# Spilled activations in long runs, last rotary products two steps later, and all of w2 dequantized during fc1

**Trace summary.** The page is one execution under the profiler, slowest core; times in us unless marked ns, Lnnn a source line. Parts: engine busy times, 40 slices in busy tenths (PEclk is TensorE's granted clock), DMA queues, the critical chain, the costliest instruction groups (busy, mean ns, idle before and its releaser), DMA issues.

```text
span 972.3 us, 15484 instructions; the slowest of 8 cores (962.0 to 972.3 us)
## 1 busy us (share of the span) xinstructions
PE 890.2 (92%) x6494; PEld 447.7 (46%) x6494; DVE 441.7 (45%) x757; ACT 454.8 (47%) x573; POOL 78.6 (8%) x162
## 2 busy tenths in 40 slices
PE   1778988999999998877999999999999999999997
PEld 1455445454645464444444444344444444444443
DVE  3575777666666766566222221110043333423333
ACT  4763777887988887687333334333110000000000
POOL 1332211011001003200000000000000000000000
PEclk9999999999999999978999999999999999999999
DMA  9852979695757755421899999993844323341210
GB/s 233 215 122 70 246 206 228 185 223 156 240 185 194 219 185 181 122 90 37 240 274 284 254 233 211 259 266 109 239 155 160 141 95 121 142 147 59 76 55 32
DMA packets 87317, 167.44 MB, mean 172 GB/s; under 512 B 8160, under 2 KB 45168, under 8 KB 86128
## 3 DMA queue, kind: packets, MB, share of 16 engines
q1 hardware_dynamic: 74464, 148.03, 50.6%
q0 software_dynamic: 12784, 18.43, 10.3%
HBM read 130.31 MB, written 35.66 MB: 171 GB/s over the span
## 4 chain that ended last, share of the span: by engine, by line
PE 68%; DVE 10%; ACT 9%; DMA 8%; issue 2%; POOL 1%; SPq 1%; DVEq 0%; POOLq 0%
PE ps L1233 23%; PE ps L1195 21%; ACT pb L645 6%; PE ps L1212 6%; PE ps L1022 5%; DMA swp<-raw 5%; PE ps L981 4%; PE ps L1128 4%; PE ps L1147 4%; DMA xbuf<-x 2%; DMA w1t<-w_deq 2%; DVE raw L757 1%; DVE dqo L747 1%; POOL swp L531 1%; ACT xnb L606 1%
## 5 line engine op out<-in xcount | busy, mean ns | idle before, releaser
L645 ACT ACTIVATE pb<-ps,negub 128x1024 bf16<-128x1024 f32 (+1 forms) x320 | 295.2, 983 | 66.8 <-PE ps L1128 64.6
L1195 PE MATMUL ps<-xn,w1t 128*128 128x512 bf16 x1024 | 225.8, 381 | 3.0 <-DMA w1t<-w_deq 2.9
L1195 PEld LDWEIGHTS ps<-xn,w1t 128*128 128x128 bf16 x1024 | 99.8, 98 | 121.6 <-ACT yst L665 3.4
L665 ACT ACTIVATE yst<-ps,b 128x512 bf16<-128x512 f32 x128 | 87.2, 687 | 146.1 <-PE ps L1195 133.7
L671 ACT ACTIVATE tf<-tf 128x512 f32<-128x512 f32 x32 | 20.2, 630 | 257.8 <-DVE tf L951 257.8
L1022 PE MATMUL ps<-xn,wqk 128*128 128x512 bf16 x448 | 119.1, 385 | 2.1 <-DVE run L801 1.4
L1147 PE MATMUL ps<-v_tm,pb 128*128 128x65 bf16 x2176 | 101.7, 196 | 18.4 <-DVE o_all L890 9.9
L1147 PEld LDWEIGHTS ps<-v_tm,pb 128*128 128x128 bf16 x2176 | 88.4, 99 | 59.8 <-issue 32.3
L1233 PE MATMUL ps<-w2a,ybuf 128*128 128x512 bf16 x512 | 115.7, 379 | 0.0
L1128 PE MATMUL ps<-qk,qk 64*128 64x512 bf16 (+3 forms) x640 | 102.9, 366 | 12.4 <-ACT pb L645 9.8
L1233 PE MATMUL ps<-w2b,ybuf 128*128 128x512 bf16 x500 | 113.1, 379 | 0.0
(11 more groups left out here) (100 smaller groups left out, 578.3 us busy)
## 6 DMA issues: line engine op xcount, KB each, us to landing
dqi<-fc_q SPq DMA_DIRECT2D x64, 512.0 KB, 7.2
dqs<-fc_scales SPq DMA_DIRECT2D x64, 512.0 KB, 8.6
y_spill<-yst SPq DMA_DIRECT2D x32, 512.0 KB, 7.0
ybuf<-y_spill SPq DMA_DIRECT2D x7, 2048.0 KB, 9.1
w_deq<-dqo SPq DMA_DIRECT2D x40, 256.0 KB, 3.0
xbuf<-x SPq DMA_DIRECT2D x16, 512.0 KB, 7.1
w1t<-w_deq SPq DMA_DIRECT2D x32, 256.0 KB, 7.1
xt<-x SPq DMA_DIRECT2D x16, 512.0 KB, 4.0
```

The lines of the kernel that those rows point to most:

```text
L645: w.at(e.activation(fap(pbuf[n_done % 6], [[512, 2], [1, n]], offset=off), fap(ps[i], [[512, 2], [1, n]], offset=off), AF.Exp, bias=bias, ...
L665: w.at(e.activation(yst[f % 3][:, 512 * tg:512 * (tg + 1)], ring[n % 4], AF.Silu, bias=b1[:, f:f + 1]), s_fc1, n + 1).then_inc(s_silu, 1)
L1195: last = e.matmul(ring[n % 4], w1t[f % 4][:, 128 * fc:128 * (fc + 1)], xn[:, S * fc + 512 * tg:S * fc + 512 * (tg + 1)], start=(fc == 0), ...
```

**Old kernel.**

| what | us |
|---|---|
| timed runs, lowest / median / highest | 976.59 / 1049.97 / 1077.85 |
| profiled execution: its own time | 973.89 |
| its span on the slowest core | 972.3 |
| spans of the eight cores | 962.0 to 972.3 |

**Reference program.**

```python
xn = layernorm(x)                                    # x: 2048 x 1024 per core
q, k, v = xn @ Wq, xn @ Wk, xn @ Wv                  # 16 heads of 64
q, k = rope(q), rope(k)
s = softmax(causal(q @ k.T / 8)) @ v @ Wo
h = layernorm(xn) * ln_gamma + ln_beta
w1 = (fc1_q - 128) * fc1_scales                      # int32 codes, a scale per 128 rows and column
y = silu(h @ w1 + fc1_bias)                          # 2048 x 4096
w2 = (fc2_q - 128) * fc2_scales
g = silu(xn + 0.5 * (y @ w2 + fc2_bias))
out = x + s * g
```

**Modification.** Four edits. The spill buffer y_d is laid out by partition, so that a chunk's store writes one run of 4 KB per partition where it wrote eight runs of 512 B; the loads, which read one run of 16 KB per partition, now read 32 runs of 512 B, and the first of them is split in two. Attention dequantizes 32 pieces instead of 40; the 32 of w2 are all dequantized in fc1, five in four chunks, into their place. The products of the last head pair's rotary embedding are issued two steps later. The loads of Wo start three chunks later. Where `N_ATT - NFC` stands unchanged (the w2a loads, the wait for them), it is now 0.

```diff
--- before.py
+++ after.py
@@ -35,7 +35,7 @@
 VS = H * VW
 LEAD = 40.0
 LAST_FILL = 147
-N_ATT = 40
+N_ATT = 32
 
 
 class Waits:
@@ -182,7 +182,7 @@
                 self.sq_read[(m, j, tg)] = sq_use
                 if m == NP - 1:
                     if j == 1:
-                        self.due[s + 3].append(("rope7", tg, 0))
+                        self.due[s + 5].append(("rope7", tg, 0))
                 elif tg == 3:
                     sin = s + (4 if m == 5 else 5)
                     add = max(sin + 2, 20 * (m - 1))
@@ -243,7 +243,7 @@
     msk_d = nc.dram_tensor("cmask", [128, 128], F32, kind="ExternalInput")
     out_d = nc.dram_tensor("out", [S, D], F32, kind="ExternalOutput")
 
-    y_d = nc.dram_tensor("y_spill", [8 * 128, NFC * 256], BF16, kind="Internal")
+    y_d = nc.dram_tensor("y_spill", [128, NFC * S], BF16, kind="Internal")
     w1_d = nc.dram_tensor("w1_deq", [NFC * 128, D], BF16, kind="Internal")
     w2_d = nc.dram_tensor("w2_deq", [F, D], BF16, kind="Internal")
     g2_d = nc.dram_tensor("g2_row", [16, 128], F32, kind="Internal")
@@ -426,16 +426,15 @@
                 for k in (N_ATT - 1, N_ATT - 2, N_ATT - 3):
                     w.wait_ge(d_dqout[dq_set(k)], 16 * (k // 3 + 1))
 
+            def y_part(g, lo, hi):
+                e.dma_start(out=fap(ybuf[g % 3], [[256, hi - lo], [1, 256]], offset=256 * lo),
+                            in_=bass.AP(y_d, S * lo + 256 * g, [[NFC * S, 128], [S, hi - lo], [1, 256]])).then_inc(d_y[g % 3], 16)
+
             def load_y(g):
-                if g == 0:
-                    w.wait_ge(s_dq, n_jobs)
-                    w.wait_ge(d_yout[(NFC - 4) % 3], 16 * ((NFC - 4) // 3 + 1))
-                    e.dma_start(out=ybuf[0][:, 0:256 * (NFC - 3)], in_=y_d[0:128, 0:256 * (NFC - 3)]).then_inc(d_y[0], 16)
-                    return
                 w.wait_ge(*((s_fc1, 4 * NFC) if g < 3 else (s_fc2, 4 * (g - 2))))
                 for f in (NFC - 1, NFC - 2, NFC - 3):
                     w.wait_ge(d_yout[f % 3], 16 * (f // 3 + 1))
-                e.dma_start(out=ybuf[g % 3][:], in_=y_d[128 * g:128 * (g + 1), :]).then_inc(d_y[g % 3], 16)
+                y_part(g, 0, NFC)
 
             def load_xt(t):
                 if t >= 2:
@@ -481,13 +480,17 @@
                         dq_load(k)
                 if f < N_ATT - NFC:
                     e.dma_start(out=w2a[:, 1024 * f:1024 * (f + 1)], in_=w2_d[128 * f:128 * (f + 1), :]).then_inc(d_w2, 16)
-                if 2 <= f < n_jobs - N_ATT:
-                    dq_load(N_ATT + f)
+                if 2 <= f < 26:
+                    for i in range(f + (f - 2) // 4, f + 1 + (f - 1) // 4):
+                        dq_load(N_ATT + i)
+                if f == NFC - 5:
+                    w.wait_ge(s_dq, n_jobs)
+                    y_part(0, 0, NFC - 8)
                 if f == NFC - 1:
-                    load_y(0)
+                    w.wait_ge(d_yout[(NFC - 4) % 3], 16 * ((NFC - 4) // 3 + 1))
+                    y_part(0, NFC - 8, NFC - 3)
                 w.wait_ge(s_silu, 4 * (f + 1))
-                e.dma_start(out=bass.AP(y_d, 256 * f, [[NFC * 256, 128], [128 * NFC * 256, 8], [1, 256]]),
-                            in_=fap(yst[f % 3], [[256, 8], [1, 256]])).then_inc(d_yout[f % 3], 16)
+                e.dma_start(out=y_d[:, S * f:S * (f + 1)], in_=yst[f % 3][:]).then_inc(d_yout[f % 3], 16)
 
             load_xt(0)
             load_xt(1)
@@ -588,7 +591,7 @@
                 w.wait_ge(d_dqout[dq_set(k)], 16 * (k // 3 + 1))
             w.wait_ge(s_h, NCH)
             for i in range(NCH):
-                w.wait_ge(s_fc1, 4 * (i + 17))
+                w.wait_ge(s_fc1, 4 * (i + 20))
                 e.dma_start(out=wo[:, 1024 * i:1024 * (i + 1)], in_=wo_d[128 * i:128 * (i + 1), :]).then_inc(d_wo, 16)
 
         def scalar_prog(e):
@@ -1217,7 +1220,7 @@
             def fc2(t):
                 g, i = t // 2, (t // 2) % 3
                 z = ps[3 - 2 * (t % 2)]
-                w.wait_ge(d_y[i], 16 * (g // 3 + 1))
+                w.wait_ge(d_y[i], 16 * (g // 3 + (2 if i == 0 else 1)))
                 w.wait_ge(d_w2, 16 * (N_ATT - NFC))
                 w.wait_ge(s_dq, n_jobs)
                 if t >= 2:
```

**Forecast.** It took TensorE's matmuls to set fc1's pace, with DMA having nothing to spare, and TensorE to bound everything from fc2 on. From 973.9 us it took 4 for attention and 1 more: 969 us, range 956 to 986 us.

**After the run.** The kernel now needs 0.69% more time.

The changed kernel takes 984.76 us (median of 7 runs) beside 978.83 us for the kernel before (7 runs). The ratio is 1.0069, with a 95% interval of 1.004 to 1.0099: slower by about 7 us. A few runs, most of them near 1030 to 1100 us, had the cores of a die at a lower clock and are left out of every ratio. The profiled execution took 984.72 us, its slowest core has a span of 983.2 us (before: 972.3).

The account below looks back on a forecast made before the run.

Parts of the forecast that it names:

- Fewer packets pay for the added bytes: In fc1: y stores of 128 pieces of 4 KB, not 1,024 of 512 B, offset the bytes of 1.25 dequantizations a chunk.
- so fc1 keeps 7.35 us a chunk: In fc1: TensorE's chunk stays at 7.35 us, and at best fc1 gets back its 3 us wait.
- 285 GB/s: In fc1: DMA rate for 2.1 MB a chunk with 1.25 dequantizations, against 250 GB/s with one; wo comes on top later.
- The y loads in 512 B pieces fall where there is room: After fc1: y loads come where DMA has room; everything from fc2 on is bound by TensorE and keeps its length.
- Attention gains 4 us: In attention: VectorE sheds eight dequantizations, 9.8 us, mostly off the path; later products remove its 3.7 us waits; counted 4 us.
- long runs buy nothing: Rival in fc1: at 264 GB/s a chunk takes 7.95 us, 0.6 us more in 24 chunks; no chance of its own.
- 993 us: Kernel time if long runs buy nothing: some 20 us more in fc1, with wo's share.

**Why the prediction was wrong.**

The main cause of the outcome: the changed kernel loads w2's pieces at 1.25 a chunk, but VectorE's program pairs each of the first 16 pieces with one evacuation (a copy of transposed attention outputs out of PSUM), and TensorE supplies those outputs once per chunk. SyncE, whose next load waits for a dequantization to free one of two buffers, falls a chunk behind (one y store went out 14.7 us after the last, two chunks of 7.35 us), and with it the y stores and w1 loads that stand behind these loads in its program. fc1 grew from 229.7 to 241.1 us in the mean of the cores; TensorE's waits in it, for w1 tiles and for ScalarE, whose buffers the late stores held, went from 1.0 to 9.5 us, and the rest is matmuls at a lower granted clock. With VectorE's order alone changed to 1.25 pieces per evacuation it took 230.8 us, and the kernel 971.96 us (0.9954 of before); with VectorE's order left as it was, but the y stores and w1 loads issued by ScalarE, fc1 took 230.5 us and the kernel 971.62 us (0.9968). Either link undone gives nearly all of it back (10.3 and 10.6 of 11.4 us), so both are needed: pieces that come late, and one program in which everything waits behind them.

The prediction forecast 969 us, a gain of half a per cent, in a range of 956 to 986 us. The time lies in the range, but on the other side of before: 1.0069, clear of 1.

- Fewer packets pay for the added bytes, "so fc1 keeps 7.35 us a chunk". The second half, from the bytes to the time, is the step that failed: the sum put fc1 at 1 us less than before, and it took 11.4 us more. The load of the DMA engines was worked out as 285 GB/s spread evenly, without asking whether the other engines' programs let it be even. It was not: 245 GB/s up to 600 us with a fifth of the DMA engines idle, then 281 and 300 GB/s. By 586 us 16 pieces were done, as before, but 16 were left and not 8. The pairing could be read from the code, and the wait of VectorE for the transposes (25.5 us, ten times) stood in the trace of before. With VectorE's order evened out, fc1 took 230.8 us.
- The first half, that fewer packets pay for the added bytes, was right within the noise, once the order was even. With the short runs put back fc1 took 252.5 us in place of 241.1, and the DMA share from 520 to 560 us was 0.95 in place of 0.80 at nearly the same GB/s. With an even order fc1 took 230.8 us against 229.7 before, with ranges over the cores that overlap (227.7 to 233.6 and 227.8 to 233.0).
- The y loads in 512 B pieces fall where there is room. Right: from the last fc1 matmul to the end every kernel but one took 282.9 us in the mean of the cores, and that one 283.2, although such a load now lands in 11.7 us where it took 9.1.
- Attention gains 4 us, from eight dequantizations less and from the later products. Half right: only the second reason is shown. VectorE's waits for the exchanged halves, 1.9 to 4.4 us on the cores before, are gone on all cores of every kernel with the later products. By the start of fc1 that gains 3.5 us (455.9 to 452.4 us, with 32 pieces in attention) or 4.9 us (454.3 to 449.4, with 40), by the mean span of all compared runs 2.0 us (979.4 to 977.4, with 32). The eight dequantizations taken out, 9.8 us of VectorE, show no gain: 454.3 to 455.9 us with the early products, 449.4 to 452.4 with the late ones. Kernels whose attention is the same program differ by 2.7 us here (449.8 to 452.5), so a loss is not shown either.
- The strongest way to the other side was "long runs buy nothing". It named the wrong mechanism: they bought 11.4 us of fc1, and the stop came from the order of issue. That its 993 us is what the kernel took with the short runs put back (992.56 and 995.39 us) is luck: that kernel also has the uneven order, which this sum did not count. That Wo starts three chunks later, which the prediction only touched, made no difference that could be told: with its old start the kernel took 982.30 us (1.0057).

**What to carry to other kernels.**

Before moving work to another stage, go through the program of every engine that handles it there and look for a fixed pairing with work of another rate; a pair "one of these, one of those" silently caps the faster one. Then see what stands behind the capped work in the same in-order program: a queue of transfers that waits for buffers should not also carry the stores and loads that the bound engine needs within a chunk or two. An average rate that fits the DMA engines says nothing until the order of issue is known to be even.

**What the runs showed of the hardware.**

Runs of 512 B on the DRAM side of a store cost clearly more than runs of 4 KB: 0.95 of the DMA engines' time at 241 GB/s against 0.80 at 245 GB/s, in the same 40 us of two kernels that differ in the layout of y alone. The Trainium skill, "DMA: Bandwidth & Descriptors", section "Specifications", puts the least transfer for line rate at 512 B. This case's traces do not agree: the longer run still gained. The layout also moved the partitions' runs from 16 KB to 128 KB apart, and no run separates that from their length.

Moving transfers from SyncE's to ScalarE's queue bought no DMA speed: the share from 600 to 650 us stayed at 1.00, and a w1 load issued from 600 to 680 us landed in 20.1 us in place of 12.8. It bought 10.6 us of fc1 all the same (241.1 to 230.5 us), because the transfers no longer stood behind another's wait, which took up to 8.1 us a time. The Trainium skill, "DMA: Bandwidth & Descriptors", section "Issuing engines are not separate DMA queues", says that transfers of all issuing engines share the 16 DMA engines, and that a second issuing engine saves only the time to start them, usually small. The trace agrees with the first; with the second it does not, since the wait of an in-order program has to be counted too.

A stop of TensorE was at times followed by a lower clock. On the slowest core it stood for 2.47 us until 616.32 us, and the granted clock from 616 to 620 us was 0.57, for most of that stretch the lower of its two levels (1.2 and 2.4 GHz). Behind the stop of 2.77 us that ended at 649.16 us it stayed at 1.00.
